# Expert down projection: two of three blocks in three fp32r passes, with the index copies and the down loads moved

### Which function is being tuned?

```python
H, I, E, TOP_K = 512, 352, 64, 8
...
def _mlp(x, gw, uw, dw):
    return jax.nn.silu(x @ gw.T) * (x @ uw.T) @ dw.T
x = hidden_states.reshape(B * S, H)          # 512 x 512
rw = _route(x, gate_w, gate_bias)            # 8 experts a token
expert_out = jax.vmap(lambda gw_, uw_, dw_: _mlp(x, gw_, uw_, dw_))(Wg, Wu, Wd)
routed = jnp.einsum('eth,te->th', expert_out, rw)
shared = _mlp(x, Sg, Su, Sd)
out = (routed + shared).reshape(B, S, H)
```

### What does the change do?

The first two blocks of the down product become fp32r products in three passes; the third stays fp32. For that ScalarE casts the two blocks of down weights (128x1024), GpSimd subtracts to get their low part, and VectorE makes a low part of the hidden values. The index columns for gather and scatter are copied by VectorE in pairs, no longer by GpSimd. All down loads are issued by SyncE on the queue of the gate and up loads, one tile behind these; ScalarE issues none. Two weight subtractions of a later layer stand ahead of the first gathers on GpSimd.

```diff
@@ TensorE
-                    for j, (i0, w) in enumerate(IJ):
-                        last = nc.tensor.matmul(PS[:, 3, :], hT[0:w, j, :], wdn[k][0:w, j, :],
-                                                start=(j == 0), stop=(j == 2))
+                    nc.tensor.matmul(PS[:, 3, :], hT[0:IJ[2][1], 2, :], wdn[k][0:IJ[2][1], 2, :], start=True, stop=False)
+                    pe.wait_ge(dl_ready, i + 1)
+                    for j in range(2):
+                        for h3, w3 in ((hT_hi, wdn_hi[k % 2]), (hT_lo, wdn_hi[k % 2]), (hT_hi, wdn_lo[k])):
+                            last = nc.tensor.matmul(PS[:, 3, :], h3[:, j, :], w3[:, j, :],
+                                                    start=False, stop=(j == 1 and w3 is wdn_lo[k]))
@@ ScalarE
-                def load_down(r, k):
...
-                    act.dma_start(wdn[k][:, 0:2, :].rearrange("p c n -> p (c n)"),
-                                  a["w_dna2"][ev, :, :].rearrange("e p n -> (e p) n")).then_inc(w_dn[k], 16)
...
+                def down_high(r, k):
+
+                    i = NBUF * r + k
+                    act.wait_ge(w_dn[k], 32 * (r + 1))
+                    if not (isinstance(r, int) and r == 0 and k < 2):
+                        act.wait_ge(y_made, i - 1)
+                    nc.scalar.copy(wdn_hi[k % 2], wdn[k][:, 0:2, :]).then_inc(dh_ready, 1)
 
                 def step(r, k, final=False):
                     silu(r, k)
                     if not (final and k == NBUF - 1):
                         rows_high(*tile_after(r, k))
+                    down_high(r, k)
                     if not (final and k >= NBUF - 2):
                         weights_high(*tile_after(*tile_after(r, k)))
                     if not (isinstance(r, int) and r == 0 and k == 0):
                         rows_out_copy(*tile_before(r, k))
-                        if not (final and k):
-                            load_down(*(tile_before(r + 1, k) if k else (r, NBUF - 1)))
@@ VectorE
-                    nc.vector.tensor_copy(hT[:, 0:2, :], PS[:, 2, 0:2 * P].rearrange("p (a b) -> p a b", a=2))
-                    nc.vector.tensor_copy(hT[0:96, 2, :], PS[0:96, 2, 2 * P:3 * P]).then_inc(ht_ready, 1)
+                    src = PS[:, 2, 0:2 * P].rearrange("p (a b) -> p a b", a=2)
+                    nc.vector.tensor_copy(hT_hi, src).then_inc(hh_ready, 1)
+                    nc.vector.tensor_copy(hT[0:96, 2, :], PS[0:96, 2, 2 * P:3 * P])
+                    dve.wait_ge(hh_ready, i + 1)
+                    nc.vector.tensor_tensor(hT_lo, src, hT_hi.bitcast(F32), ALU.subtract).then_inc(ht_ready, 1)
+
+                def columns(r, k, final):
...
+                        last = nc.vector.tensor_copy(cols[:, k, :], pairs[:, k, at])
+                    last.then_inc(cols_set, 1)
@@ GpSimd
+                def down_low(r, k):
+
+                    pool.wait_ge(dh_ready, NBUF * r + k + 1)
+                    nc.gpsimd.tensor_tensor(wdn_lo[k], wdn[k][:, 0:2, :], wdn_hi[k % 2].bitcast(F32),
+                                            ALU.subtract).then_inc(dl_ready, 1)
...
                 with pool.Fori(2, n) as r:
                     for k in range(NBUF):
                         gather(r, k)
+                        down_low(*tile_after(r - 1, k))
                         scatter(r - 1, k)
@@ SyncE
+                for k in range(NBUF):
+                    load_gu(1, k)
+                    if k:
+                        load_dn(1, k - 1)
+                with sp.Fori(2, n) as r:
                     for k in range(NBUF):
-                        load(r, k)
+                        load_gu(r, k)
+                        load_dn(*tile_before(r, k))
+                load_dn(n - 1, NBUF - 1)
```

More of the change, by code:

```diff
@@ L66, in perceiver @@
         x = sb("x", [P, NT, D])
-        xnT = sb("xnT", [P, NC, T])
+        with nc.sbuf_tensor("xnT", [P, NC, T], F32) as xnT:
+            pass
+        xnT_r = sb("xnT_r", [P, NC, T], F32R)
         with nc.sbuf_tensor("qbd", [P, NC, B, P], F32) as qbd:
@@ L140, in perceiver @@
         idle = Arena(flat(xnT[:, :, :]))
+        dn_at = m.at
         wdn = [m.view(3, D), idle.view(3, D)] + [m.view(3, D) for _ in range(2)]
+        wdn_lo = [Arena(R0_r, dn_at).view(2, D), Arena(flat(xnT_r[:, :, :])).view(2, D)]
+        wdn_lo += [Arena(R0_r, dn_at + i * 3 * D).view(2, D) for i in (1, 2)]
         m.view(NC, P)
@@ L146, in perceiver @@
         hid = m.view(I)
+        hT_hi = Arena(R0_r, m.at).view(2, P)
         hT = m.view(3, P)
@@ L202, in perceiver @@
         w_tab = sb("w_tab", [P, NCOL])
-        gcol = sb("gcol", [P, NBUF], I32)
-        scol = sb("scol", [P, NBUF], I32)
+        cols = sb("cols", [P, NBUF, 2], I32)
         eot = sb("eot", [P, 2])
@@ L222, in perceiver @@
         qraw, qzero = (R1[:, 2 * NC * SP + i * P:2 * NC * SP + (i + 1) * P] for i in range(2))
-        kh = [[sb(f"kh{i}{half}", [P, KN[3]], F32R) for half in "hl"] for i in range(2)]
-        qb = [[sb(f"qb{i}{half}", [P, P], F32R) for half in "hl"] for i in range(2)]
+        kq = sb("kq", [P, 4 * KN[3] + 4 * P], F32R)
+        kh = [[kq[:, (2 * i + half) * KN[3]:(2 * i + half + 1) * KN[3]] for half in range(2)] for i in range(2)]
+        qb = [[kq[:, 4 * KN[3] + (2 * i + half) * P:4 * KN[3] + (2 * i + half + 1) * P] for half in range(2)]
+              for i in range(2)]
+        m = Arena(kq[:, :])
+        wdn_hi = [m.view(2, D) for _ in range(2)]
+        hT_lo = m.view(2, P)
         wkv_hi, wkv_lo = ([square(S_r, slot_at(i), NC) for i in ii] for ii in ((0, 2), (1, 3)))
@@ L275, in perceiver @@
         xg_ready = sem("xg_ready"); xl_ready = sem("xl_ready"); wh_ready = sem("wh_ready"); wl_ready = sem("wl_ready"); y_made = sem("y_made"); y_ready = sem("y_ready"); y_added = [sem(f"y_added{i}") for i in range(2)]
-        gcol_set = sem("gcol_set"); scol_set = sem("scol_set"); acc_in = sem("acc_in")
+        cols_set = sem("cols_set"); dh_ready = sem("dh_ready"); dl_ready = sem("dl_ready"); hh_ready = sem("hh_ready"); acc_in = sem("acc_in")
         ctx_ld = [sem(f"ctx_ld{c}") for c in range(4)]
@@ L1128, in first_dve @@
             nc.vector.tensor_copy(w_tab[:, :], PS[:, 0, TAB + NCOL:TAB + 2 * NCOL]).then_inc(tables, 1)
+            dve.wait_ge(tables, 1)
+            nc.vector.tensor_copy(cols[:, :, 1], idx_tab[:, 0:NBUF]).then_inc(cols_set, NBUF)
             weights_low(0, 0)
@@ L1946, in _, with expert, load_gu @@
             def _(sp):
-                def load(r, k):
+                def expert(r, k):
+                    return bass.ds(sp.value_load(eot_row[0:1, column(r, k)], min_val=0, max_val=E - 1), 1)
+                def load_gu(r, k):
                     i = NBUF * r + k
-                    e = sp.value_load(eot_row[0:1, column(r, k)], min_val=0, max_val=E - 1)
-                    ev = bass.ds(e, 1)
-                    if not isinstance(r, int):
+                    ev = expert(r, k)
+                    if not (isinstance(r, int) and r == 0):
                         sp.wait_ge(u_made, i - NBUF + 1)
@@ L1957, in load, with load_dn @@
                                  a["w_gu2"][ev, :, :].rearrange("e p n -> (e p) n")).then_inc(w_gu[k], 16)
-                    if not isinstance(r, int):
-                        return
-                    if k == 1:
+                def load_dn(r, k):
+                    i = NBUF * r + k
+                    ev = expert(r, k)
+                    if not (isinstance(r, int) and r == 0):
+                        sp.wait_ge(y_made, i - NBUF + 1)
+                    elif k == 1:
                         sp.wait_ge(sh_u, 2 * NT)
@@ L1971, in _ @@
                 for k in range(NBUF):
-                    load(0, k)
+                    load_gu(0, k)
+                    load_dn(0, k)
                     if k == NBUF - 1:
@@ L1975, in _ @@
                         sp.dma_start(acc[0][0:T, :].rearrange("(t p) d -> p t d", p=P), x[:, :, :]).then_inc(acc_out, 16)
-                with sp.Fori(1, n) as r:
+                for k in range(NBUF):
[3 more added lines that the diff above has]
+                with sp.Fori(2, n) as r:
                     for k in range(NBUF):
-                        load(r, k)
+                        load_gu(r, k)
+                        load_dn(*tile_before(r, k))
+                load_dn(n - 1, NBUF - 1)
                 for c, (k0, w) in enumerate(KC):
@@ L2000, in gather @@
                     i = NBUF * r + k
-                    pool.wait_ge(tables, 1)
+                    col_set, turned = (count(pool, v) for v in (i + 1, i - NBUF + 1))
                     pool.wait_ge(rows_out, 32)
                     if not (isinstance(r, int) and r == 0):
[L2004 to L2008, removed]
+                        pool.wait_ge(xg_made, turned)
+                    pool.wait_ge(cols_set, col_set)
                     pool.indirect_dma_start(out=xg[k], out_offset=None, in_=xrow,
```

(54 more changed lines are left out.)

### Where does the old version spend its time?

The page is one execution under the profiler, slowest core; times in us unless marked ns, Lnnn a source line. Parts: engine busy times, 40 slices in busy tenths (PEclk is TensorE's granted clock), DMA queues, the critical chain, the costliest instruction groups (busy, mean ns, idle before and its releaser), DMA issues.

```text
span 1690.4 us, 35168 instructions
## 1 busy us (share of the span) xinstructions
PE 1637.6 (97%) x13779; PEld 1354.7 (80%) x13781; DVE 965.6 (57%) x2065; ACT 636.5 (38%) x845; POOL 446.5 (26%) x453
## 2 busy tenths in 40 slices
PE   8999999999999999899999999999999999999896
PEld 5666677777787777778998998989889899897583
DVE  3877577666666675554445454444444444444476
ACT  1232156666655665124324233242333422423021
POOL 3110255555555555111203013030030300300100
PEclk9999999999999999999999999999999999999898
DMA  8003399999999997202002011020010200202100
GB/s 301 13 6 114 134 368 334 344 329 331 343 342 343 340 323 243 91 1 67 19 2 79 7 47 38 1 80 6 25 56 6 79 7 2 79 1 101 57 1 26
DMA packets 68476, 214.91 MB, mean 127 GB/s; under 512 B 13107, under 2 KB 30771, under 8 KB 58497
## 3 DMA queue, kind: packets, MB, share of 16 engines
q1 hardware_dynamic: 38656, 153.03, 25.2%
q10 hardware_dynamic: 15360, 43.26, 7.4%
q0 software_dynamic: 14336, 16.83, 4.8%
HBM read 208.07 MB, written 21.76 MB: 136 GB/s over the span
## 4 chain that ended last, share of the span: by engine, by line
PE 93%; DVE 3%; ACT 2%; issue 1%; DMA 1%; POOL 0%; POOLq 0%; DVEq 0%; SPq 0%; ACTq 0%
PE PS L1299 18%; PE PS L1290 17%; PE PS L2077 14%; PE PS L2100 9%; PE PS L1317 6%; PE PS L1337 6%; PE PS L1354 3%; PE PS L385 3%; PE PS L741 2%; PE PS L443 2%; PE PS L2061 2%; PE PS L406 1%; PE PS L757 1%; PE PS L2089 1%; PE PS L1375 1%
## 5 line engine op out<-in xcount | busy, mean ns | idle before, releaser
L1299 PE MATMUL PS<-S_r 128*128 128x256 f32 x2496 | 327.8, 286 | 1.9 <-DVE kh0l L1492 1.9
L1299 PEld LDWEIGHTS PS<-S_r 128*128 128x128 f32 x2496 | 303.4, 189 | 28.9 <-issue 24.5
L1290 PE MATMUL PS<-S_r 128*128 128x384 f32 (+1 forms) x1536 | 308.0, 350 | 0.0
L2077 PE MATMUL PS<-S_r,R_r 128*128 128x352 f32 x1152 | 298.1, 349 | 1.7 <-DVE R_r L2216 1.7
L1290 PEld LDWEIGHTS PS<-S_r 128*128 128x128 f32 x1536 | 266.7, 188 | 10.7 <-DVE kh1l L1492 2.0
L2077 PEld LDWEIGHTS PS<-S_r,R_r 128*128 128x128 f32 x1152 | 198.9, 188 | 20.8 <-issue 18.5
L1450 ACT COPY S<-PS 128x512 f32<-128x512 f32 (+1 forms) x128 | 64.3, 502 | 269.5 <-PE PS L1337 269.5
L1230 POOL COPY S<-qbd 128x128 f32<-128x128 f32 x32 | 9.4, 293 | 584.6 <-PE PS L1317 572.0
L1503 DVE CUSTOM_DVE_ANT_0 R<-PS,maskadd 128x384 f32<-128x384 f32 (+1 forms) x256 | 136.1, 569 | 24.1 <-PE PS L1317 23.0
L1485 DVE TENSOR_TENSOR R<-PS,vbias 128x256 f32<-128x256 f32 (+1 forms) x208 | 87.9, 423 | 96.0 <-PE PS L1299 91.7
L1213 POOL TENSOR_TENSOR S_r<-S,S_r 128x1536 fp32r<-128x1536 f32 (+2 forms) x31 | 113.7, 3687 | 77.5 <-ACT S_r L1421 77.4
(11 more groups left out here) (261 smaller groups left out, 2469.2 us busy)
## 6 DMA issues: line engine op xcount, KB each, us to landing
R<-in_w_gu SPq DMA_DIRECT2D x34, 1408.0 KB, 17.3
R<-in_w_dna ACTq DMA_DIRECT2D x45, 512.0 KB
qbd<-in_w_gu SPq DMA_DIRECT2D x16, 1408.0 KB
S<-in_w_gu SPq DMA_DIRECT2D x16, 1408.0 KB
S<-in_ctxT SPq DMA_DIRECT2D x24, 768.0 KB, 4.6
R<-in_w_dnb ACTq DMA_DIRECT2D x45, 192.0 KB
xnT<-in_w_dna ACTq DMA_DIRECT2D x15, 512.0 KB
S<-in_ctxT SPq DMA_DIRECT2D x8, 898.0 KB, 6.3
```

The costliest lines, as they stand in the source:

```text
L1290: last = nc.tensor.matmul(PS[:, bank, 0:n], w3[0][:, cc, f0:f0 + P], x3[i][:, cc, 0:n], start=(cc == 0 and w3 is wkv_hi and x3 is ctx_hi), ...
L1299: last = nc.tensor.matmul(PS[:, bank, 0:256], x3[need][:, cc, k0:k0 + P], w3[1][:, cc, f0:f0 + 256], start=(cc == 0 and w3 is wkv_hi and x ...
L2077: last = nc.tensor.matmul(PS[:, gu, 0:I], x3[:, c, :], w3[:, c, gu, :], start=(c == 0 and x3 is hi[0] and w3 is hi[1]), stop=(c == NC - 1 ...
```

### What were the times without the change?

| what | before |
|---|---|
| time, median of 3 (lowest to highest) | 1691.38 us (1689.89 to 1693.54) |
| the profiled execution's own time | 1692.39 us |
| its span | 1690.4 us |
| TensorE busy, whole span | 1637.6 us (97%) |
| VectorE / ScalarE / GpSimd busy, whole span | 965.6 / 636.5 / 446.5 us |
| 300 to 400 us, in the expert stage: TensorE / VectorE / ScalarE / GpSimd busy | 100.00 / 69.08 / 60.09 / 54.36 us |
| 300 to 400 us: granted clock, DMA share, rate | 1.00, 0.99, 338 GB/s |
| 220 to 260 us: DMA share, rate | 1.01, 360 GB/s |
| ScalarE cast of 128x1408 (L1931), mean | 1363 ns |
| GpSimd subtraction of 128x1536 (L1213), mean | 3687 ns |
| GpSimd index copies in 300 to 600 us: scol (L2020) / gcol (L2005), mean | 1005 / 738 ns |
| VectorE copy of two hidden blocks, 128x256 (L2225), mean | 424 ns |

### What was predicted before the run?

TensorE was taken to set the pace at 7.22 us a tile; saving 22 us would end at 1669 us, but DMA, nearly as long, was expected to leave 11 us of gain: 1680 us, range 1668 to 1693.

### What happened to the run time?

Slower: a run takes 1.1% more time than it did.

| | before | after |
|---|---|---|
| median | 1692.11 us | 1710.69 us |
| lowest to highest | 1689.89 to 1693.54 us (4 runs) | 1709.64 to 1712.28 us (4 runs) |
| ratio to before | | 1.011, 95% interval 1.0097 to 1.0123 |
| span of the profiled execution | 1690.4 us | 1707.8 us |

The change made the kernel 18.6 us slower. One of the 16 runs beside the first three took 2714 us at a granted clock of 0.555 instead of 0.99, and the ratios leave it out.

The account below looks back on a forecast made before the run.

Parts of the forecast that it names:

- TensorE saves 0.35 us a tile: Expert stage: two fp32 down blocks (1.72 us) become six fp32r passes (1.37 us), 22 us less over 64 tiles.
- The added work lies beside the path: ScalarE's cast (1.0 us) fits a wait, GpSimd's subtraction (2.5 us) has a whole step, VectorE gains 0.6 us a tile.
- DMA takes back half of the gain: DMA transfers take about 7.2 us a tile; the tile falls only about half way, to 7.05 us, 11 us in all.
- The way to a slower kernel: One load queue makes down weights late, ScalarE's casts delay the next gate: 0.15 us a tile, 1701 us; chance of slower 0.14.
- 1.74 us of index copies: GpSimd's index copies in each tile, which its new subtraction of about 2.5 us replaces.

Follow-up runs that it names:

- the first three: Changed kernel with VectorE subtracting the down weights (1688.37 us) or GpSimd subtracting 16 columns a block (1684.1 us); kernel before plus an unused GpSimd subtraction (1707.56 us).

### Why was the prediction wrong?

The prediction was 1680 us, with a range of 1668 to 1693 us; the kernel took 1710.7 us, against 1692.1 us before.

The main cause of the 18.6 us is that GpSimd's new subtraction of the down weights (128x1024, 2.4 us) starts, in most tiles, just ahead of VectorE's two subtractions of the gate and up weights and stops the first of them for as long as it runs. The pair took 5.12 us instead of 3.16 us, VectorE was busy 96.4 us of 100 instead of 69.1 us, and TensorE waited in every tile for what VectorE makes behind the pair. Making GpSimd wait until the pair was done, with every operation kept, brought the kernel from 1710.7 to 1692.6 us. Giving the subtraction to VectorE itself brought it to 1688.4 us, 0.3% under the kernel before.

Point by point:

- TensorE saves 0.35 us a tile, which would end at 1669 us: right. With GpSimd's subtraction cut to 16 columns a block and 0.16 MB a tile less to load, the down product took 2.25 instead of 2.58 us, the tile 6.86 us, and the kernel 1669.1 us.
- The added work lies beside the path, with VectorE under 6 us a tile: this is the step that failed. Each engine's work was added up by itself. The sum holds for VectorE alone: with GpSimd's subtraction moved out of the way VectorE was busy 73 us of 100, about 5.3 us of a tile of 7.21 us. It left out that the two engines hold each other up: in the changed kernel VectorE was busy about 7.2 us of a tile of 7.47 us, 2 us of it standing still behind GpSimd.
- DMA takes back half of the gain, 11 us, which ends at 1680 us: the mechanism was right and the size too small. With GpSimd's subtraction cut to 16 columns a block, ScalarE waited for gate and up loads, the queues filled 101% of the engines' time and the kernel took 1684.1 us; with 0.16 MB a tile less to load it took 1669.1 us. So of the 22 us that TensorE saves, DMA takes back 15 us. In the changed kernel this played no part, as VectorE was slower than DMA.
- The way to a slower kernel was seen in the common load queue, with down weights late at ScalarE: it did not happen. ScalarE waited for no load in the changed kernel between 300 and 600 us, and the runs that brought the time back left the queue alone.

The sign was in the trace of the kernel before. GpSimd's copy of one index column, 128x1, took 1005 ns in the mean, too long for one element a partition. The timeline of the kernel before shows it beside VectorE's subtraction:

```profile
429.10 1.62 DVE L1939 TENSOR_TENSOR R_r<-R,S_r 128x1408 fp32r<-128x1408 f32 x1
...
429.79 0.97 POOL L2020 COPY scol<-idx_tab 128x1 int32 x1 [1.64 <-ACT x L2158]
```

The copy ends at 430.76 us, as VectorE's subtraction does (430.72 us). So it is in 61 of the 64 tiles: the copy begins inside a VectorE subtraction and ends 0.04 us after it. The three that fell clear took 0.18 us, and with a GpSimd subtraction added to the kernel before, where the copy mostly fell clear, it took 0.19 us. The prediction counted 1.74 us of index copies as work that goes away. Of that, about 0.8 us was waiting for VectorE. The other copy (L2005, 738 ns in the mean) fell clear of VectorE's subtractions from 300 to 600 us; in 59 of the 64 tiles it began while the scatter ahead of it on GpSimd was still on record, and in three tiles, clear of both, it took 0.19 to 0.20 us. So its length had another cause, and it too was little work.

### What carries over to other kernels?

Before work goes to GpSimd, look at what VectorE runs at that moment: in these traces subtractions of two SBUF operands on both engines added up as if they were on one. A tiny GpSimd operation with a long duration, which ends where a VectorE subtraction ends, is the sign that the two already meet; a long duration alone is not. A wait that moves the GpSimd work to where VectorE reads PSUM costs little, and here gave 18.1 of 18.6 us back. Where TensorE and DMA both fill the tile, a faster TensorE gains only down to DMA's time, and bytes have to go as well.

### What did the runs show of the hardware that was not expected?

- GpSimd's and VectorE's two-input subtractions exclude each other: 3.59 instead of 1.62 us for a VectorE subtraction that began 0.3 us after a GpSimd one of 2.40 us, and 2.31 instead of 1.91 us for a GpSimd one that began 0.55 us before a VectorE one ended. VectorE operations with one operand in PSUM did not slow down beside a GpSimd subtraction (0.69 us for 128x512 that lies wholly beside it, as before, in two kernels).
- GpSimd's gather seems to be held by VectorE as well. With GpSimd's subtraction made to wait for VectorE's pair, the gather's instruction, begun 0.75 us into the pair at 412.13 us, took 1.80 us; in the changed kernel, where it fell between pairs, it took 1.05 us. The difference is about what was left of VectorE's first subtraction (413.75 - 412.88 = 0.87 us). That it is the same hold is read from the times only; no run isolated it.
